# Last graph convolution: edge rows are loaded into the gather's buffer, and the gather adds onto them

## The edit

In the last convolution alone there is no `edge` buffer. SyncE loads the edge rows into `src_h`; GpSimd waits for that load before each gather, and the gather carries an add, so that its rows are added to what lies in `src_h`. TensorE sums the tile with one matmul in place of two.

```diff
             src_h = sb("src_h", [P, RING, P])
-            edge = sb("edge", [P, RING, P])
+            edge = None if last_layer else sb("edge", [P, RING, P])
+            edge_to = src_h if last_layer else edge
...
+            adding = dict(compute_op=ALU.add) if last_layer else {}
...
                         wait_for(pool, staged, n + 1)
+                        if last_layer:
+                            wait_for(pool, edge_loaded[j // U], 16 * used(it, j, 0, RING) + 16)
                         pool.nop(nofuse=True)
                         pool.indirect_dma_start(src_h[:, j, :], None, source[:, :],
-                                                bass.IndirectOffsetOnAxis(ap=idx_now[:, j, 0:1], axis=0)).then_inc(gathered[j], 16)
+                                                bass.IndirectOffsetOnAxis(ap=idx_now[:, j, 0:1], axis=0),
+                                                **adding).then_inc(gathered[j], 16)
...
                     g = 2 * it + hf
                     wait_apart(sp, agg_done, U * g - U)
-                    sp.dma_start(edge[:, hf * U:(hf + 1) * U, :], self.ins["edge"][bass.ds(g * (U * P), U * P), :]
+                    sp.dma_start(edge_to[:, hf * U:(hf + 1) * U, :], self.ins["edge"][bass.ds(g * (U * P), U * P), :]
...
-                        nc.tensor.matmul(a_ps[s][:, 0:P], src_h[:, r, :], same[:, s, :], start=True, stop=False)
-                        nc.tensor.matmul(a_ps[s][:, 0:P], edge[:, r, :], same[:, s, :], start=False, stop=True).then_inc(agg_done, 1)
+                        last = nc.tensor.matmul(a_ps[s][:, 0:P], src_h[:, r, :], same[:, s, :], start=True, stop=last_layer)
+                        if not last_layer:
+                            last = nc.tensor.matmul(a_ps[s][:, 0:P], edge[:, r, :], same[:, s, :], start=False, stop=True)
+                        last.then_inc(agg_done, 1)
```

## What the kernel has to compute

```python
def _graph_conv(h, edge_fea, src, dst, inv_sqrt_deg, W, b, residual, act):
    m = h[src] + edge_fea
    agg = jax.ops.segment_sum(m, dst, num_segments=h.shape[0])
    rst = agg @ W + b
    rst = rst * inv_sqrt_deg
    if residual:
        rst = rst + h
    if act:
        rst = jax.nn.relu(rst)
    return rst
...
h = _graph_conv(h, edge_fea, src, dst, inv_sqrt_deg, W2, b2, False, False)
```

## The kernel as it stood

| | before |
|---|---|
| time, median of 3 runs (lowest to highest) | 3107.58 us (3100.37 to 3110.11) |
| span of the profiled execution | 3108.8 us |
| PE busy, whole span | 2673.3 us (86%) |
| POOL busy, whole span | 1961.0 us (63%) |
| last convolution: first gather, start of last scatter | 2592.40 us, 3101.42 us |
| 2610 to 3086 us: PE, DVE, ACT, POOL busy | 437, 178, 64, 365 of 476 us |
| 2610 to 3086 us: granted clock of PE, DMA share | 0.50, 0.32 |
| gather (L1090) and scatter (L1099), mean on POOL | 986 and 1011 ns (2600 to 3000 us) |
| one scatter after another at the end | every 1.28 us |
| load of seven edge tiles (448 KB), issue to landing | 3.3 / 3.7 / 4.1 us (min / median / max) |

### One profiled run, no edit

The page is one execution under the profiler, slowest core; times in us unless marked ns, Lnnn a source line. Parts: engine busy times, 40 slices in busy tenths (PEclk is TensorE's granted clock), DMA queues, the critical chain, the costliest instruction groups (busy, mean ns, idle before and its releaser), DMA issues. The chain is left out here.

```text
span 3108.8 us, 61561 instructions
## 1 busy us (share of the span) xinstructions
PE 2673.3 (86%) x12167; PEld 2189.7 (70%) x12167; DVE 1792.1 (58%) x7124; ACT 1238.8 (40%) x4423; POOL 1961.0 (63%) x2086
## 2 busy tenths in 40 slices
PE   6777883088888879999997999998999998988887
PEld 5566673077677768878886888886888886877775
DVE  7787994066666658888885444444444443433332
ACT  6887994011111137777773222222222221111110
POOL 6766777677777767777774444443444444777777
PEclk9999997599999989999996555555555555555555
DMA  8999883034434334444443444443444443333332
GB/s 216 251 247 229 312 301 141 24 123 128 135 123 132 131 100 147 144 149 157 150 145 122 151 152 148 154 147 123 134 145 146 142 146 101 105 92 98 96 94 65
DMA packets 276284, 454.37 MB, mean 146 GB/s; under 512 B 54350, under 2 KB 138196, under 8 KB 276182
## 3 DMA queue, kind: packets, MB, share of 16 engines
q1 hardware_dynamic: 209872, 351.12, 35.9%
q0 software_dynamic: 62784, 100.54, 11.9%
q10 hardware_dynamic: 3526, 1.64, 0.2%
HBM read 249.71 MB, written 206.15 MB: 147 GB/s over the span
## 5 line engine op out<-in xcount | busy, mean ns | idle before, releaser
L1090 POOL DMA_INDIRECT c_src_h<-h_table,c_idx_now x588 | 568.4, 967 | 634.1 <-ACT c_idx_now L1199 575.3
L1002 PE MATMUL r_y_ps<-w,r_ht_masked 128*128 128x256 f32 x3136 | 756.8, 385 | 0.0
L1002 PEld LDWEIGHTS r_y_ps<-w,r_ht_masked 128*128 128x128 f32 x3136 | 576.4, 194 | 64.5
L1230 PE MATMUL c_a_ps<-c_same,c_src_h 128*128 128x128 f32 x1176 | 465.1, 499 | 80.3 <-DMA c_src_h<-h_table,c_idx_now 68.9
L1166 DVE SCALAR_TENSOR_TENSOR c_agg_t<-joins,c_agg_t,c_a_ps 128x128 f32<-128x128 f32 (+1 forms) x588 | 204.4, 348 | 524.9 <-PE c_p_ps L1238 524.4
L1238 PE MATMUL c_p_ps<-gb_row,ones 1*128 1x128 f32 x1176 | 465.7, 497 | 0.0
L1230 PEld LDWEIGHTS c_a_ps<-c_same,c_src_h 128*128 128x128 f32 x1176 | 294.5, 310 | 215.2 <-issue 167.2
L1238 PEld LDWEIGHTS c_p_ps<-gb_row,ones 1*128 1x128 f32 x1176 | 292.5, 308 | 132.0 <-issue 132.0
L1211 ACT ACTIVATE c_local_h<-c_local_h 128x128 f32<-128x128 f32 x392 | 121.8, 311 | 647.2 <-DVE c_local_h L1175 643.2
L1237 PE MATMUL c_p_ps<-gw,c_agg_t 128*128 128x128 f32 x1176 | 373.9, 422 | 0.0
L1231 PE MATMUL c_a_ps<-c_same,c_edge 128*128 128x128 f32 x1176 | 373.1, 421 | 0.0
(11 more groups left out here) (137 smaller groups left out, 4502.8 us busy)
## 6 DMA issues: line engine op xcount, KB each, us to landing
h_table<-h_ring SPq DMA_DIRECT2D x196, 256.0 KB
c_edge<-in_edge SPq DMA_DIRECT2D x84, 448.0 KB, 3.7
x_ring<-in_x SPq DMA_DIRECT2D x98, 256.0 KB
p_table<-p_out_ring SPq DMA_DIRECT2D x98, 256.0 KB
result<-res_ring SPq DMA_DIRECT2D x98, 256.0 KB
r_pair_bc<-pairs SPq DMA_DIRECT2D x56, 448.0 KB
c_res<-h_table SPq DMA_DIRECT2D x56, 448.0 KB, 3.9
h_table<-c_local_h SPq DMA_DIRECT2D x56, 448.0 KB, 4.3
```

What stands on the lines that cost most here:

```text
L1002: last = nc.tensor.matmul(y_ps[s][:, 0:2 * P], ht_masked[:, (j - Y) % 7, q, :], w[:, 2 * q:2 * q + 2, :].rearrange("c r o -> c (r o)"), st ...
L1090: pool.indirect_dma_start(src_h[:, j, :], None, source[:, :], bass.IndirectOffsetOnAxis(ap=idx_now[:, j, 0:1], axis=0)).then_inc(gathered[ ...
L1230: nc.tensor.matmul(a_ps[s][:, 0:P], src_h[:, r, :], same[:, s, :], start=True, stop=False)
```

## On the chip

Run time went up by 3.6%.

The changed kernel is slower. Its median is 3216.86 us (3216.47 to 3217.41, 4 runs) beside 3106.53 us for the kernel before (3100.37 to 3110.11, 4 runs): a ratio of 1.0356, with a 95% interval of 1.0341 to 1.0371.

A forecast was written before the change was run, and what follows sets the result against it. The prediction took GpSimd to bound the last convolution: 3107.6 us plus 4.5 us for the late first gather gave 3112 us, and 2 us for a longer adding gather made it 3114 us. The range was 3103 to 3165 us.

The forecast's parts named there:

- GpSimd paces the stage, TensorE doesn't: Last convolution: GpSimd sets the pace with gathers every 2.61 us; TensorE's four matmuls take 2.30 us and wait for rows.
- The forecast's size for the matmul: Last convolution, TensorE: the removed edge matmul's two passes of 0.42 us a tile, 196 x 0.84 = 165 us, worth nothing.
- A late first gather: Start of the last convolution: the first gather must wait until the edge load lands, adding 4 to 5 us, once.
- Later groups don't wait for their edge rows: Last convolution, later groups: edge loads land before their first gather; for the last group, a margin of 12.8 us.
- The time of the adding gather: Last convolution, GpSimd: open term, 0.99 us if unchanged; every 0.1 us more adds 20 us; 2 us put in.
- The way to a faster end: Gap before each gather: if partly a TensorE wait, 0.1 us less each, 20 us, near 3092 us; faster by over 0.3%: 0.05.

## Review

### Why the prediction was wrong

The main cause: an indirect gather that adds to its destination takes 1.57 us of GpSimd to issue, a plain one 0.99 us. In the last convolution GpSimd issues a gather and a scatter for each of 196 tiles without any spare time, so the 0.58 us come on top of every tile. That is 196 x 0.58 = 114 us of the stage's 121 us, and the medians went from 3106.5 to 3216.9 us. With the add alone taken out, and all else of the change kept, the kernel took 3112.8 us.

- **GpSimd paces the stage, TensorE doesn't: right.** The forecast gave the removed edge matmul no worth, and it had none. Before, a tile cost TensorE 2.30 us where nothing held it, and GpSimd 2.61 us. With the matmul gone and a plain gather, the tile stayed at 2.61 us and the stage took 520.5 us, against 517.4 us with the matmul. The 3.1 us between them are the later start. The forecast's size for the matmul, 165 us of TensorE's time, was too large, though it didn't enter the sum: its two passes of 0.42 us overlap with each other and with their neighbours, and TensorE's busy time fell by 49.75 us over some 115 tiles, 0.43 us a tile or 85 us in all.
- **A late first gather, 4 to 5 us once: right in kind, a little large.** The first gather began 4.45 us after the edge load was sent in the changed kernel and 4.25 us with the plain gather, instead of 0.99 us: 3.3 to 3.5 us.
- **Later groups don't wait for their edge rows: right.** The last edge load was sent at 3149.82 us and the last gather issued at 3190.47 us, so the first gather of its group of seven tiles came near 3190.47 - 6 x 3.21 = 3171.2 us. The load took 3.7 us to land, which leaves 17.7 us. The gap ahead of each gather stayed at 0.30 us.
- **The time of the adding gather: the step that failed.** The prediction named GpSimd's time for a gather that adds as the open term, said rightly that each 0.1 us on a gather adds 20 us, and then put 2 us in for all of it, that is 0.01 us a gather. It measured 0.58 us, nearly sixty times that. The upper end of the range, 3165 us, allowed for 0.27 us a gather. The scatters between the gathers grew by 0.02 us each, 3.8 us in all, which the sum didn't have either. The sum was led by the rows at hand: they held only plain transfers, and the one that was new was given the price of the one that was known.
- **The way to a faster end, a wait on TensorE hidden in the 0.30 us ahead of each gather: refuted.** The gap is 0.30 us in every kernel, with TensorE 90% busy (before), 73% (plain gather, no edge matmul) and 60% (changed).

What the 0.58 us are made of, as far as runs show it: not the data, as a quarter of the bytes left the gather at 1.572 us; mostly not the rows, as 16 rows in place of 128 still took 1.338 us, longer than a plain gather of 128. The pair of gathers with 64 rows (1.434 us adding, 0.923 us plain) and the pair with 128 rows put it at about 0.43 us for the instruction and 1.2 ns for each row, 0.15 us at 128 rows. An adding gather with fewer rows also had fewer packets, so the small part may go by either. What GpSimd does in the 0.43 us no trace shows.

The Trainium skill, "DMA: Bandwidth & Descriptors", section "SWDGE vs HWDGE vs iDMA", says that for transfers issued from GpSimd a program on that engine computes the descriptors, which tell the DMA engines what to move, and that only such transfers can accumulate element by element. The first agrees with this case as far as it goes: the cost showed up as GpSimd's own busy time, 1.57 us beside 0.99 us, and not as a wait. By the second, which no run here tried, the add couldn't be moved to one of SyncE's transfers to get it off GpSimd.

### What to carry to other kernels

An adding DMA isn't a free add: here it moved work from TensorE, which had 10% to spare, to GpSimd, which had none, and the price was 0.58 us for each instruction. Before fusing arithmetic into an indirect transfer, look at how much of the stage the issuing engine is busy, its issue gaps included, and multiply the unknown extra of one instruction by their count; where 0.1 us is worth 20 us, the range has to be wide enough for it. As most of the extra was fixed for each instruction, a small adding gather cost nearly as much as a large one (1.34 us for 16 rows, 1.57 us for 128); whether fewer and larger ones would pay wasn't tried.

The convolution just ahead of the last has the opposite balance, as GpSimd scatters nothing there. In the kernel before, from 2200 to 2500 us (the same columns as above: PE, PEld, DVE, ACT, POOL):

```profile
2200.00:2500.00 300.00, 300.00 (x1045) 241.69 (x1045) 143.40 (x523) 86.42 (x391) 125.08 (x131) 0.50 0.46 143
```

TensorE was busy throughout and GpSimd 125.08 us of 300. That is where the fused add would take work from the engine that sets the pace; no run tried it.

### What the runs showed of the hardware that was not expected

An adding gather goes out in more packets. The page's row of GpSimd's queue, before and after:

```profile
q0 software_dynamic: 62784, 100.54, 11.9%
```

```profile
q0 software_dynamic: 84736, 100.54, 13.4%
```

The bytes are the same and the packets are (84736 - 62784) / 196 = 112 more for each gather, 144 in place of 32. With 64 rows there were 80 and with 16 rows 32, which fits 16 packets and one for each row; a plain gather had 32 at 64 rows and at 128.

Plain gathers far ahead of the change moved too. A gather of a relational stage, on line L774, which the change leaves as it is, in the traces of before and after (duration min/median/max in ns, first and last start in us):

```profile
L774 POOL DMA_INDIRECT r_src_h<-h_table,r_idx_now x196: 954/958/1004, 615.4 to 1108.0; - x196
```

```profile
L774 POOL DMA_INDIRECT r_src_h<-h_table,r_idx_now x196: 940/944/1016, 611.6 to 1098.7; - x196
```

The same gather took 958 ns in the kernel before, 955 and 956 ns in the two other kernels without an add, and 944, 944, 944 and 952 ns in the four with one. From the first to the last of them it is 492.6 us before and 487.1 us after, 5.5 of the 15.3 us that the earlier stages were shorter. The last convolution began at 2591.4, 2593.4 and 2586.7 us in the three kernels without an add, and between 2576.1 and 2585.9 us in the four with one. What makes plain gathers differ by up to 14 ns stays open: one profile of each kernel can't tell the program from the run.
